# The last accumulations ordered by token halves, and the result stored in four transfers

## The diff under test

The last two experts (14 and 15) are accumulated by halves of the tokens: first tiles 0 to 3 of both, then tiles 4 to 7 of both. The gate of expert 15 is computed in two instructions, one for each half, so that its first half can be signalled by itself. VectorE signals after each half of the output additions, and SyncE stores each half in two transfers (one for each 64 partitions), four in all. The count of accumulation signals falls from 17 to 16.

```diff
-... ("att3", T), ("l3", 17)):
+... ("att3", T), ("l3", 16)):
...
-            sp.wait_ge(x_final, 1)
-            for bb in range(2):
-                sp.dma_start(io["y"][8 * bb:8 * bb + 8].rearrange("t s d -> s t d"), X[64 * bb:64 * bb + 64, :, :])\
-                    .then_inc(stored, 16)
-            sp.wait_ge(stored, 32)
+            for p in range(2):
+                sp.wait_ge(x_final, p + 1)
+                for bb in range(2):
+                    at = 8 * bb + 4 * p
+                    sp.dma_start(io["y"][at:at + 4].rearrange("t s d -> s t d"),
+                                 X[64 * bb:64 * bb + 64, 4 * p:4 * p + 4, :]).then_inc(stored, 16)
+            sp.wait_ge(stored, 64)
...
-                dve.tensor_tensor(A3[e % 2], A2[e % 6], SPREAD[i], ALU.mult).then_inc(l3_gated, 1)
+                if e < 15:
+                    dve.tensor_tensor(A3[e % 2], A2[e % 6], SPREAD[i], ALU.mult).then_inc(l3_gated, 1)
+                else:
+                    for p in range(2):
+                        dve.tensor_tensor(half(A3[e % 2], p), half(A2[e % 6], p), half(SPREAD[i], p), ALU.mult)\
+                            .then_inc(l3_gated, 1)
...
                 if t % 4 == 0:
-                    dve.wait_ge(acc_full, ACC_COUNT["l3"] + 16 + t // 4)
+                    dve.wait_ge(acc_full, ACC_COUNT["l3"] + 15 + t // 4)
...
-            ins.then_inc(x_final, 1)
+                if t % 4 == 3:
+                    ins.then_inc(x_final, 1)
...
                 u = e - L3_LAG - 1
-                if u >= 0:
+                if 0 <= u < 14:
                     pe.wait_ge(l3_gated, u + 1)
-                    accumulate(A3[u % 2], w_l3[:, 2, u, :], u == 0, u == 15)
+                    accumulate(A3[u % 2], w_l3[:, 2, u, :], u == 0, False)
+            for p in range(2):
+                for u in (14, 15):
+                    pe.wait_ge(l3_gated, 15 if u == 14 else 16 + p)
+                    for t in range(4 * p, 4 * p + 4):
+                        c = slice(128 * t, 128 * t + 128)
+                        ins = pe.matmul(ACC[:, c], A3[u % 2][:, c], w_l3[:, 2, u, :], start=False, stop=True,
+                                        skip_group_check=True)
+                ins.then_inc(acc_full, 1)
```

More of the change, by code:

```diff
@@ L91 @@
 _n = 0
-for _name, _k in (("att0", T), ("eo", T), ("att1", T), ("l1", 10), ("l2", 65), ("ff", 2), ("att3", T), ("l3", 17)):
+for _name, _k in (("att0", T), ("eo", T), ("att1", T), ("l1", 10), ("l2", 65), ("ff", 2), ("att3", T), ("l3", 16)):
     ACC_COUNT[_name] = _n
```

## The computation

```python
def _L3_ffn_ref(x, Wg, bg, w1, b1, w2, b2, w3, b3):
    K = 32
    B, S, D = x.shape
    E, _, O = w1.shape
    logits = jnp.einsum('bsd,de->bse', x, Wg) + bg
    probs = jax.nn.softmax(logits, axis=-2)
    pv = jnp.transpose(probs, (0, 2, 1))
    vals, idx = jax.lax.top_k(pv, K)
    bidx = jnp.arange(B)[:, None, None]
    tok = x[bidx, idx]
    ...
    h = jax.nn.relu(jnp.einsum('bekd,edo->beko', tok, w1) + b1b)
    h = jax.nn.relu(jnp.einsum('bekd,edo->beko', h, w2) + b2b)
    h = jnp.einsum('bekd,edo->beko', h, w3) + b3b
    out = h * vals[..., None]
    outputs = jnp.zeros((B, S, O), x.dtype).at[bidx, idx].add(out)
    return outputs
...
    x = x + _L3_ffn_ref(_layernorm(x, axis=-1), L3_ffn_Wg, ...)
    return x
```

## The kernel as it stood

| what | value |
| --- | --- |
| time, median of 3 runs | 694.55 us (693.56 to 697.4) |
| time of the profiled execution | 694.61 us |
| span of the profiled execution | 692.7 us |
| TensorE matmul (PE) busy | 600.5 us, 87% |
| TensorE weight load (PEld) busy | 475.6 us, 69% |
| VectorE (DVE) busy | 484.9 us, 70% |
| ScalarE (ACT) busy | 234.9 us, 34% |
| GpSimd (POOL) busy | 318.3 us, 46% |
| mean granted TensorE clock | 0.927 of full speed |

### Its profile

How to read it: one execution, slowest core, us unless ns; L and a number is a source line. 1 busy time by engine, 2 the same in 40 slices (tenths; PEclk the granted TensorE clock), 3 DMA queues, 4 the chain that set the end, 5 groups by cost and what they waited for, 6 DMA issues and landing times. The chain is left out here.

```text
span 692.7 us, 12786 instructions
## 1 busy us (share of the span) xinstructions
PE 600.5 (87%) x5205; PEld 475.6 (69%) x5205; DVE 484.9 (70%) x820; ACT 234.9 (34%) x425; POOL 318.3 (46%) x286
## 2 busy tenths in 40 slices
PE   3797969789956888899999999999997689779996
PEld 1255834567844467888888888888884525657886
DVE  3987288666566758779787888888664667467664
ACT  0373535633413343113030404040303148265540
POOL 5523145000022268969696969697807258100000
PEclk9896989969975999999999999999999889799999
DMA  9900060000000107959494958586704000007311
GB/s 278 311 18 1 2 238 2 2 0 1 1 0 0 24 20 198 242 125 258 102 256 109 255 122 222 129 215 160 198 11 182 1 1 2 1 2 303 125 61 31
DMA packets 25993, 72.89 MB, mean 105 GB/s; under 512 B 5632, under 2 KB 11504, under 8 KB 25328
## 3 DMA queue, kind: packets, MB, share of 16 engines
q1 hardware_dynamic: 23248, 65.24, 35.5%
q10 hardware_dynamic: 2688, 6.84, 3.3%
HBM read 66.76 MB, written 1.11 MB: 98 GB/s over the span
## 5 line engine op out<-in xcount | busy, mean ns | idle before, releaser
L1732 PEld LDWEIGHTS psum<-stage,big 128*128 128x128 f32 x1280 | 152.9, 193 | 6.4 <-issue 1.6
L1732 PE MATMUL psum<-stage,big 128*128 128x128 f32 x1280 | 155.3, 277 | 1.5 <-DVE big L1411 1.5
L629 POOL TENSOR_TENSOR rstd<-vareps,minus_half 128x4 f32<-128x4 f32 x22 | 22.8, 1035 | 175.1 <-DVE vareps L1027 175.1
L702 POOL TENSOR_TENSOR big<-big 128x512 f32<-128x512 f32 x43 | 55.2, 1284 | 8.2 <-DVE big L1398 8.2
L1398 DVE TENSOR_TENSOR big<-psum,big 128x1024 f32<-128x1024 f32 x43 | 52.4, 1220 | 6.1 <-PE psum L1599 5.4
L1597 PE MATMUL psum<-KX_r,ctxR_sb_r 128*128 128x512 f32 x128 | 54.4, 425 | 0.0
L1599 PE MATMUL psum<-KX_r,PT_r 128*128 128x512 f32 x128 | 50.6, 395 | 0.0
L1598 PE MATMUL psum<-stage_r,PT_r 128*128 128x512 f32 x128 | 50.1, 391 | 0.0
L881 ACT ACTIVATE KX_r<-stage 128x1280 fp32r<-128x1280 f32 x8 | 10.2, 1273 | 105.5 <-DMA stage<-in_w_l 105.5
L1597 PE MATMUL psum<-PT_r,stage_r 128*128 128x512 f32 x100 | 45.2, 452 | 0.5 <-DVE PT_r L1071 0.3
L933 ACT ACTIVATE PB<-PB,rsum 128x64 f32<-128x64 f32 x128 | 31.6, 340 | 38.9 <-DVE rsum L1390 38.9
(11 more groups left out here) (277 smaller groups left out, 1398.6 us busy)
## 6 DMA issues: line engine op xcount, KB each, us to landing
stage<-in_w_l SPq DMA_DIRECT2D x16, 512.0 KB, 7.1
gate_ring<-kept_outputs SPq DMA_DIRECT2D x32, 256.0 KB, 8.3
VX<-kept_outputs SPq DMA_DIRECT2D x32, 256.0 KB, 4.5
stage<-in_w_l ACTq DMA_DIRECT2D x1, 4224.0 KB, 31.5
OC<-kept_outputs SPq DMA_DIRECT2D x16, 256.0 KB, 9.6
XT<-kept_outputs SPq DMA_DIRECT2D x16, 256.0 KB, 8.5
small<-kept_outputs SPq DMA_DIRECT2D x16, 256.0 KB, 7.8
PB<-kept_outputs SPq DMA_DIRECT2D x16, 256.0 KB, 6.0
```

What stands on the lines that cost most here:

```text
L702: settle(pool.tensor_tensor(yb[:, :, 0:4, :], yb[:, :, 0:4, :], yb[:, :, 4:8, :], ALU.add))
L1732: ins = pe.matmul(ACC[:, 128 * t:128 * t + 128], x[:, 128 * t:128 * t + 128], w, start=first and t % 4 == 0, stop=True, skip_group_check=True)
```

## Measured

Change in run time: -0.29%.

The kernel with the change took 693.46 us (median of 22 runs, 689.54 to 696.14), the kernel before beside it 695.52 us (22 runs, 693.31 to 697.53). The ratio is 0.9971, with a 95% interval of 0.9957 to 0.9984: faster by 0.3%, inside half a per cent.

A forecast was written before the change was run, and what follows sets the result against it. TensorE sets the pace, with additions, store issues and landing as a tail behind it. Earlier issue and shorter landing move the last landing from about 692.1 to 690.95, 1.1 us off 694.55: 693.4 us, range 692.0 to 695.0.

The forecast's parts named there:

- its two terms: End path: last transfer issues at 688.25 instead of 688.5; 128 KB lands in 2.7 us, against 3.4 to 3.6.
- The landing of 128 KB: Last pair of output transfers: 2.7 us, put between 2.3 for 64 KB and 3.4 to 3.6 for 256 KB.
- The first pair of transfers hides: Store of the first token half: two issues, 0.67 us each, over by 687.1, before the second half is ready.
- The additions would end 0.1 us earlier: Output additions after TensorE's last matmul: the last ends near 687.55 instead of 687.68, about 0.1 us gained.
- the last issue would start 0.25 us earlier: Last pair of output transfers: issues from 687.6, the last at 688.25 instead of 688.5.
- a stall of at most 0.1 to 0.2 us for the gate in two pieces: TensorE at the last expert: gate's first half ends near 683.6, second-to-last expert's first half near 683.7; stall at most 0.1 to 0.2.
- An issue of half the size might be shorter: Issues of the output store: possibly below 0.67 us each, which would add up to 0.3 us of gain.
- The way to the other side: End of kernel: landing is fixed cost, four transfers queue, gate pieces stall TensorE by 0.4 us, giving 695.0 us.

The follow-up runs named there:

- a repeat: The whole change again with no edit, against the same kernel before: 692.99 us (12 runs), ratio 0.9975.
- the first comparison: The kernel with the whole change against the kernel before beside it: 693.46 us against 695.52 us (22 runs each), ratio 0.9971.

## Afterwards

### Why the prediction was right

The forecast was 693.4 us, 1.15 us below the 694.55 known then. The gain was to come from the end of the program, where the last pair of transfers would be issued 0.25 us sooner and land 0.9 us faster (2.7 us after its issue instead of 3.6). Measured were 693.46 us and, in the stretch from the first matmul of the last unbroken run of accumulations to the end, a gain of 1.15 us (18.99 to 17.84, and 17.87 in a repeat). The mechanism was the right one, the smaller last store; that the sum came out to a tenth was partly luck, since its two terms were off by about the same amount in opposite directions. The agreement of the totals is luck too: the kernel before, beside which the 693.46 us were measured, took 695.52 us in the same set of runs and not 694.55.

The main cause is the store. Before, two transfers of 256 KB were issued behind the last output addition and landed in 3.3 and 3.6 us; now the two of the first half are issued while the second half is still being accumulated, and only two of 128 KB are left, which land in 2.4 us. The last issue starts at the same point as before, 14.75 us into that stretch, so the 1.1 us of landing is the gain. With the new store alone, accumulations and gate as before, the stretch fell by 0.79 of the 1.15 us. With all four small transfers behind the last addition it grew by 0.27 us. Each of these stretches but that of the whole change was read from one trace.

Point by point:

- *The landing of 128 KB, put at 2.7 us between 2.3 for 64 KB and 3.4 to 3.6 for 256 KB:* it was 2.4 to 2.5. The landing was put too long by 0.2 to 0.3 us, and its gain too small: 0.9 us forecast, 1.1 measured.
- *The first pair of transfers hides:* right. In the profile of the changed kernel its issues began at 687.89 and were over about 0.4 us before the additions of the second half ended at 689.65; the second pair started at 689.68.
- *The additions would end 0.1 us earlier and the last issue would start 0.25 us earlier, with a stall of at most 0.1 to 0.2 us for the gate in two pieces:* this was the step that failed. The sum left the stall out, and it cost 0.25 us, a little over its bound: TensorE ended at 12.92 against 12.67 us and the additions 0.12 us later, not 0.1 earlier, so the last issue came no sooner. The forecast had compared the end of the gate's first half with the end of the matmuls before; but what waits for the gate is the weight load, which in the profile of the changed kernel was due near 685.27 and began at 685.54. These 0.25 us were about as much as the landing had been put too long, so the sum still came out.
- *An issue of half the size might be shorter:* hardly. The two issues of before took 0.70 and 0.64 us; the first two of after took 0.71 and 0.64, the second pair 0.60 and 0.62. Since an issue costs nearly the same for half of the bytes, four transfers cost more than two when nothing hides them.
- *The way to the other side, fixed landing cost and transfers queueing behind each other:* landing was not fixed, 2.4 us for 128 KB against 3.3 to 3.6 for 256. The queueing is real but is avoided. With the new store and the old order, the second pair stood for 0.43 us behind the issues of the first. The order by halves removes that wait by freeing the first half sooner: alone it made the stretch 0.06 us longer, and together with the store it gave the other 0.36 of the 1.15 us, in spite of its own stall.

The Trainium skill bears on this in its page "DMA: Bandwidth & Descriptors". Its section "Anatomy of one DMA — SWDGE (gpsimd) path" gives a fit, for another issue path than the one used here, of 2.0 us and the bytes at 436 GB/s; an estimate by it is 2.3 us for 128 KB and 2.6 for 256 KB. The 2.4 us measured for 128 KB agree within 0.1 us; the 3.3 to 3.6 us for 256 KB do not, and the measurement decides. By that fit, as an estimate, the landing would have gained 0.3 us; it gained 1.1. The same page's "Rules for kernel authors" says to issue a transfer early and wait late so that the fixed setup cost overlaps with compute. The two runs with four transfers in the old order agree: the stretch took 18.20 us with the first pair issued early and 19.26 us with it late.

What stays open is the size of the total. The medians fell by 2.06 us in the first comparison and 1.20 us in the second, with intervals of ratio 0.9957 to 0.9984 and 0.9959 to 0.9991. The 1.15 us of the final stretch is the part that the traces show, and both intervals hold it. Whether the program ahead of that stretch also runs slightly faster, the runs don't settle: two profiles of the same changed kernel reached the stretch at 675.56 and 673.23 us, and the kernel before at 673.71. The totals of the partial changes, too, move by more than their stretches: with the new store alone the median fell by 1.68 us (the stretch by 0.79), with all four transfers late it rose by 1.05 (the stretch by 0.27). The scatter goes along with TensorE's mean granted clock. Of 35 runs of the kernel before, the 9 with a clock of at most 0.926 of full speed had a median of 695.42 us, the 11 with at least 0.932 one of 692.81. The runs with all four transfers late had a lower mean clock than those before, 0.927 against 0.930, which may account for most of their surplus; no run shows that the change itself moves the clock.

### What to carry to other kernels

When a kernel ends with a store, count what is left after the last result: issues, one after the other, and the landing of what was issued last. Store the first half while the second is being computed, so that only a small transfer stands behind the last instruction, and order the work so that the first half is whole early enough for its issues to be over by then. A split that is not hidden costs its extra issues, and an effect of 0.2% is read from the trace of its own stretch, since total times scatter by more: here the medians of the new store alone (692.51 us) and of the whole change (692.99 us) cannot be told apart, their final stretches can (18.20 and 17.84 us).

### What the runs showed of the hardware that was not expected

The time to issue a transfer hardly depended on its size (0.71 and 0.64 us for the first two of 128 KB, 0.70 and 0.64 us for the two of 256 KB), while its landing did: 2.4 to 2.5 us after the start of the issue against 3.3 to 3.6. The 128 KB transfers landed in 2.4 to 2.5 us whether the second pair was issued right behind the first or after a gap, so that four in a row did not slow each other. An idle time of 0.18 us in TensorE's weight loads, in the middle of an unbroken run, cost 0.25 us at the end of that run: the profile counts it from the end of the load before, and the loads overlap, starting 0.111 us apart and taking 0.19 us each.
